# Cross attention, gated feed-forward, int8 attention and a 12-expert layer on one core: the down projection and the cross attention's values change their PSUM bank, small matmul groups move by one or two steps, and the dispatch's row numbers are computed first

### Which function is being tuned?

```python
x = x + tanh(g_xattn[0]) * attention_0(layernorm(x), ctx, ctx, gamma)      # per block, 8 heads over channels
x = x + tanh(g_ffn[0]) * ffn_0(layernorm(x))          # down(silu(gate(x)) * up(x)), fp8 weights, I = 768
x = x + tanh(g_xattn[1]) * attention_1(layernorm(x), ctx)   # 16 heads of 16, q, k, v and probabilities quantised
x = x + tanh(g_ffn[1]) * moe(layernorm(x))

def moe(x):                       # E = 12 experts, top 3, I = 640
    logits = x @ Wr + br
    top_vals, top_idx = top_k(softmax(logits), 3)
    ew = softmax(top_vals)
    for e in range(E):
        sel = top_idx == e
        w_e = sum(where(sel, ew, 0)) / max(sel.sum(), 1)
        h = relu(x @ w1[e] + b1[e]) @ w2[e] + b2[e]
        out = out + sel.any(-1) * (w_e * h)
    # then a pooled gate scales each block's out by 1 or 0.2
```

### What does the change do?

The ring of two banks takes up two more groups: `down`, between the fourth and the fifth `smax`, and `uz` (the first attention's values), after `z`. The down projection moves from step 5 to step 6 of a pass and no longer waits for the output's low parts; the query's turn moves from step 7 to 9, the queries from 9 to 10, the output projection from 10 to 11, the query's second turn from 11 to 12 and the turn for the experts from 12 to 13, with the work of the other engines that belongs to them. In the dispatch the one-hot matrices are handed over in three parts, the row numbers come before the softmaxes, the expert biases come from one matmul in place of six VectorE operations, and the route sums and the tiles' weights stand inside the expert loop, behind the first tile's hidden layer. The diff, cut to its core:

```diff
@@ -271,7 +272,8 @@
         eqt_w = view(p16f, 3456, [P, NT, E])
-        eqt_b = view(wattn_flat, 0, [P, NT, IT, E])
+        te5 = view(wattn_flat, 0, [P, NT, IT])
+        pick_b1 = view(wattn_flat, 512, [P, NT, IT])
         cT = view(cs_flat, 0, [P, T])[0:E, :]
@@ -448,9 +452,12 @@
         xring = [tbank[1], tbank[0]]
+        XUSES = ([("ffn", u) for u in range(FU)] + [("smax", u) for u in range(4)] + [("down", 0)]
+                 + [("smax", u) for u in range(4, NU)] + [("sexp", u) for u in range(NU)] + [("z", 0), ("uz", 0)])
+        assert len(XUSES) % 2 == 0
         def xbank(kind, u):
-            return xring[{"ffn": u, "smax": FU + u, "sexp": FU + NU + u, "z": FU + 2 * NU}[kind] % 2]
+            return xring[XUSES.index((kind, u)) % 2]
@@ -607,13 +614,13 @@
                             mask_q(b + 3, u, qmh, qh, q_high_masked)
-                    if s == 5 and has_b:
+                    if s == 6 and has_b:
                         root(b + 1, 2)
...
                         root(b + 3, 0)
-                    if s == 10 and not first:
+                    if s == 11 and not first:
                         root(b - 1, 3)
-                    if s == 13 and not first:
+                    if s == 14 and not first:
                         keep_rows(b - 1)
@@ -711,10 +718,15 @@
                 ring = len(banks) if banks else 2
-                if u >= ring:
-                    pe.wait_ge(max_ready, NU * n + u + 1 - ring)
-                elif banks is None:
+                if banks:
+                    if u >= ring:
+                        pe.wait_ge(max_ready, NU * n + u + 1 - ring)
+                elif u < 2:
                     pe.wait_ge(ffn_read, FU * n - 1 + u)
+                elif u == 5:
+                    pe.wait_ge(down_read, n)
+                else:
+                    pe.wait_ge(max_ready, NU * n + u - (1 if u != 4 else 0))
                 for t in range(2):
@@ -750,7 +762,7 @@
-                bank = mbank if what else xbank("z", 0)
+                bank = xbank("uz" if what else "z", 0)
                 if what == 0:
@@ -782,11 +794,14 @@
-            def ffn_down(n):
+            def ffn_down(n, shared=False):
                 pe.wait_ge(fuse_ready, n + 1)
+                if shared:
+                    pe.wait_ge(max_ready, NU * (n + 1) + 3)
+                bank = xbank("down", 0)
                 for i in range(FT):
                     for part in (fh, fl):
-                        last = mm(mbank[:, 0:D], part[:, i, :], wd[:, i, :],
+                        last = mm(bank[:, 0:D], part[:, i, :], wd[:, i, :],
                                   start=(i == 0 and part is fh), stop=(i == FT - 1 and part is fl))
@@ -856,47 +871,43 @@
                     turn_out(t)
-                if s == 5 and has_b:
+                if s == 6 and has_b:
+                    ffn_down(n, has_a)
+                if s == 8 and has_a:
                     if first:
-                        pe.wait_ge(qT_ready, 2 * b + 2)
                         pe.wait_ge(vT_ready, m + 1)
...
                         pe.wait_ge(low_ready["out"], t + 1)
-                    ffn_down(n)
-                if s == 7 and has_b:
-                    turn_x(n, 2, "q")
-                if s == 8 and has_a:
-                    pe.wait_ge(low_ready["q"], n + 1)
                     turn_max(m)
...
                         pe.wait_ge(mT_ready, m + 1)
+                    else:
+                        pe.wait_ge(low_ready["out"], t + 1)
+                    turn_x(n, 2, "q")
+                if s == 10 and has_b:
                     queries(n)
-                if s == 10 and not first:
+                if s == 11 and not first:
                     if has_b:
...
                     project(t)
-                if s == 11 and has_b:
+                if s == 12 and has_b:
                     if first:
...
                     turn_q(n, 0)
-                if s == 12 and not first:
+                if s == 13 and not first:
                     if has_b:
...
-                t, n, m = b - 1, b + 1, b + 2
+                m = b + 2
                 if s == 12 and has_a:
...
                 if s == 13 and has_a:
-                    if first:
-                        pe.wait_ge(qT_ready, 2 * n + 1)
-                    else:
-                        pe.wait_ge(low_ready["moe"], t + 1)
                     columns_a(m, 1)
@@ -1038,23 +1049,21 @@
-            pe.wait_ge(route_ready, 1)
-            for b in range(NB):
-                last = mm(obank[:, 0:2 * E], onesf[:, :], rw[:, b, :], start=(b == 0), stop=(b == NB - 1))
-            last.then_inc(route_summed, 1)
-            pe.wait_ge(hots_ready, 1)
-            for h in range(NH):
-                for jb in range(JB):
-                    last = mm(slot[1][:, 512 * h:512 * h + NT], A[:, jb, h * P:(h + 1) * P], B[:, jb, :],
-                              start=(jb == 0), stop=(jb == JB - 1))
+            pe.wait_ge(bias_picks, 1)
+            mm(tbank[0][:, 0:NT * IT], rows[0:E * IT, :], pick_b1[0:E * IT, :, :].rearrange("p t i -> p (t i)"),
+               start=True, stop=True).then_inc(bias_filled, 1)
+            for j in range(TOPK):
+                pe.wait_ge(hots_ready, j + 1)
+                for jb in range(j * NB, (j + 1) * NB):
+                    for h in range(NH):
+                        last = mm(slot[1][:, 512 * h:512 * h + NT], A[:, jb, h * P:(h + 1) * P], B[:, jb, :],
+                                  start=(jb == 0), stop=(jb == JB - 1))
             last.then_inc(ids_filled, 1)
...
                 pe.wait_ge(gathered[i % 2], 16 * NH * (i // 2 + 1))
-                if i == 0:
-                    pe.wait_ge(coef_ready, 1)
-                else:
+                if i >= 1:
                     pe.wait_ge(xT_ready, i)
@@ -1084,6 +1093,10 @@
                     pe.wait_ge(y_ready, i - 1)
+                elif i == 1:
+                    pe.wait_ge(coef_ready, 1)
+                else:
+                    pe.wait_ge(bias_tiles, 1)
                 for h in range(NH):
@@ -1096,9 +1109,15 @@
                 hidden(i)
+                if i == 0:
+                    pe.wait_ge(route_ready, 1)
+                    for b in range(NB):
+                        last = mm(tbank[1][:, 0:2 * E], onesf[:, :], rw[:, b, :], start=(b == 0), stop=(b == NB - 1))
+                    last.then_inc(route_summed, 1)
                 if i >= 1:
...
                 if i == 1:
+                    pe.wait_ge(coef_ready, 1)
                     for b in range(4):
@@ -1227,13 +1246,13 @@
                         high_out(t)
-                    if s == 7 and has_b:
-                        high(n, "q", xqh)
                     if s == 8 and has_a:
                         negate_max(m)
-                    if s == 11 and has_b:
+                    if s == 9 and has_b:
+                        high(n, "q", xqh)
+                    if s == 12 and has_b:
                         place_q(n, 0)
-                    if s == 12 and not first:
+                    if s == 13 and not first:
                         high_moe(t)
@@ -1291,9 +1310,6 @@
             fn(el[:, :, :], dl[:, :, :], ACT.Exp).then_inc(exps_ready, 1)
-            act.wait_ge(diff_ready, 2)
-            fn(ep[:, :, :], dp[:, :, :], ACT.Exp).then_inc(exps_ready, 1)
             def place_rows(i):
@@ -1325,6 +1341,8 @@
                 high_weights(0, q)
+            act.wait_ge(diff_ready, 2)
+            fn(ep[:, :, :], dp[:, :, :], ACT.Exp).then_inc(exps_ready, 1)
             act.wait_ge(bias_tiles, 1)
@@ -1443,7 +1460,7 @@
                 dve.wait_ge(uz_filled, n + 1)
-                tt(uz[:, :], mbank[:, 0:D], rz[:, :], ALU.mult).then_inc(uz_read, 1)
+                tt(uz[:, :], xbank("uz", 0)[:, 0:D], rz[:, :], ALU.mult).then_inc(uz_read, 1)
                 dve.wait_ge(uz_read, n + 1)
@@ -1472,7 +1489,7 @@
                 dve.wait_ge(down_filled, n + 1)
-                tt(yb[:, :], mbank[:, 0:D], dsb[:, :], ALU.mult).then_inc(down_read, 1)
+                tt(yb[:, :], xbank("down", 0)[:, 0:D], dsb[:, :], ALU.mult).then_inc(down_read, 1)
                 dve.wait_ge(down_read, n + 1)
@@ -1554,21 +1571,21 @@
                         low(t, "out", ol, oh, vout)
-                    if s == 5 and has_b:
+                    if s == 6 and has_b:
                         add_ffn(n)
                         stats(n, 2)
-                    if s == 6 and has_b:
+                    if s == 7 and has_b:
                         norm(n, 2)
-                    if s == 7 and has_b:
+                    if s == 9 and has_b:
                         low(n, "q", xql, xqh)
-                    if s == 9 and has_b:
+                    if s == 10 and has_b:
                         quantise_q(n)
-                    if s == 10 and not first:
+                    if s == 11 and not first:
                         add_out(t)
                         stats(t, 3)
-                    if s == 11 and not first:
```

(164 more changed lines are left out.)

### Where does the old version spend its time?

One profiled execution on the slowest core, in us unless ns is written; L12 is line 12 of the kernel. 1 busy time (PEld: TensorE's weight loads), 2 busy tenths in 40 slices (PEclk: granted clock), 3 DMA queues, 4 the chain that ended last, 5 costly groups with the idle time before them and its releaser, 6 DMA issues.

```text
span 804.7 us, 14627 instructions
## 1 busy us (share of the span) xinstructions
PE 574.3 (71%) x5091; PEld 387.9 (48%) x5091; DVE 585.7 (73%) x1231; ACT 393.0 (49%) x718; POOL 266.6 (33%) x407
## 2 busy tenths in 40 slices
PE   0783595696787876976977966552259998899934
PEld 0443443344444444443543443231248887788834
DVE  4586727868787778678687678664689999798923
ACT  0343223466356464554563565650156766677600
POOL 4000404214033142142151111110065777787540
PEclk9895578698698787786975967555569999999975
DMA  6200003434334343343343365671348889798632
GB/s 221 90 1 0 1 2 91 80 67 94 65 76 94 60 90 73 65 96 74 71 86 66 73 100 97 125 124 35 130 131 236 232 234 258 203 257 231 161 44 101
DMA packets 176408, 87.18 MB, mean 108 GB/s; under 512 B 139082, under 2 KB 168225, under 8 KB 176353
## 3 DMA queue, kind: packets, MB, share of 16 engines
q1 hardware_dynamic: 167521, 74.41, 38.0%
q0 software_dynamic: 8832, 12.06, 8.1%
HBM read 43.46 MB, written 9.44 MB: 66 GB/s over the span
## 4 chain that ended last, share of the span: by engine, by line
DVE 32%; PE 26%; issue 10%; ACT 8%; DMA 8%; POOL 7%; DVEq 7%; SPq 1%; ACTq 0%; POOLq 0%
DVE nmx L1503 8%; DVEq L1877 4%; ACT p16f L1205 4%; DMA ysum<-stage,scratch 4%; PE slot L817 3%; POOL ysum L662 3%; PE mbank L789 3%; PE slot L691 2%; DVE msb L1434 2%; PE mbank L691 2%; PE tbank L748 2%; PE tbank L745 2%; DVE rz L1440 1%; PE tbank L760 1%; ACT qT L1185 1%
## 5 line engine op out<-in xcount | busy, mean ns | idle before, releaser
L1205 ACT ACTIVATE p16f<-slot,nb,qsc 128x1024 f16<-128x1024 f32 x128 | 154.1, 1204 | 136.3 <-POOL nb L602 136.1
L1503 DVE TENSOR_REDUCE nmx<-slot 128x1 f32<-128x1024 f32 x128 | 156.2, 1220 | 54.8 <-PE slot L817 53.7
L817 PE MATMUL slot<-kT_flat,qT 128*128 128x512 bf16 x256 | 101.5, 487 | 45.2 <-ACT p16f L1205 45.0
L602 POOL TENSOR_SCALAR nb<-nmx,qsc 128x1 f32<-128x1 f32 x128 | 34.5, 270 | 261.4 <-DVE nmx L1503 249.2
L662 POOL DMA_INDIRECT ysum<-stage,scratch x46 | 78.4, 1705 | 44.3 <-DVE stage L1884 23.7
L574 POOL TENSOR_TENSOR rstd<-ve,neg_half 128x1 f32<-128x1 f32 x32 | 18.2, 568 | 150.4 <-DVE ve L1399 128.7
L828 PEld LDWEIGHTS obank<-vint,scratch 128*128 128x128 f16 x1024 | 46.9, 104 | 25.4 <-issue 9.5
L1323 ACT ACTIVATE ex_flat<-slot,scratch 128x256 f32<-128x256 f32 x115 | 55.4, 482 | 3.3 <-PE slot L691 3.3
L1301 ACT ACTIVATE stage<-obank 128x1024 f16<-128x1024 f16 x23 | 23.6, 1025 | 62.6 <-PE obank L1062 62.6
L1168 ACT ACTIVATE stage<-tbank 128x512 f32<-128x512 f32 x54 | 32.0, 598 | 43.1 <-PE tbank L748 43.0
L828 PE MATMUL obank<-vint,scratch 128*128 128x16 f16 x1024 | 47.8, 174 | 5.1 <-DMA scratch<-p16f 5.1
(11 more groups left out here) (348 smaller groups left out, 1483.0 us busy)
## 6 DMA issues: line engine op xcount, KB each, us to landing
scratch<-in_L_ffn_w_dram SPq DMA_DIRECT2D x46, 640.0 KB, 5.7
scratch<-p16f SPq DMA_TRANSPOSE x128, 3.1
cs_flat<-in_ctx_dram SPq DMA_DIRECT2D x1, 1024.0 KB, 5.9
xs<-in_x_dram SPq DMA_DIRECT2D x1, 1024.0 KB, 8.3
ysum<-scratch SPq DMA_DIRECT2D x1, 1024.0 KB, 4.5
xrows<-xr SPq DMA_DIRECT2D x8, 128.0 KB, 2.0
cs_flat<-ysum SPq DMA_DIRECT2D x2, 512.0 KB, 4.3
out_dram<-qm_flat SPq DMA_DIRECT2D x8, 128.0 KB, 1.8
```

What stands on the lines that cost most here:

```text
L602: nc.gpsimd.tensor_scalar(nb[:, s:s + 1], nmx[:, s:s + 1], qsc[:, s:s + 1], LN_P, ALU.mult, ALU.add).then_inc(bias_ready, 1)
L817: last = mm(slot[s % 2][:, t * 512:(t + 1) * 512], qT[:, s // 2, s % 2, :], kT[:, s // 2, t * 512:(t + 1) * 512], start=True, stop=True)
L1205: fn(p16[:, s % NP, :], slot[s % 2][:, :], ACT.Exp, scale=qsc[:, s:s + 1], bias=nb[:, s:s + 1], accum_out=sm[:, s:s + 1]).then_inc(exp_rea ...
L1503: nc.vector.tensor_reduce(nmx[:, s:s + 1], slot[s % 2][:, :], op=ALU.max, axis=AX.X, negate=True).then_inc(negmax_ready, 1)
```

### What were the times without the change?

| | |
|---|---|
| Median of 3 runs | 809.13 us (805.91 to 811.07) |
| The profiled execution's own time | 806.84 us |
| Its span | 804.7 us |
| TensorE matmul busy | 574.3 us, 71% |
| VectorE busy | 585.7 us, 73% |
| ScalarE busy | 393.0 us, 49% |
| GpSimd busy | 266.6 us, 33% |
| The chain that ended last, by engine | DVE 32%, PE 26%, issue 10%, ACT 8%, DMA 8%, POOL 7% |

### What was expected?

The loop was taken to share its path among VectorE, TensorE and ScalarE, the expert loop's first tile to have TensorE and VectorE nearly full. 809.1 - 8 (loop) - 4 (dispatch) = 797.1 us; predicted 797.5, range 786 to 808 us.

### Did it help?

New time over old: 1.0098, so slower.

| | before | changed |
|---|---|---|
| Median | 808.99 us (7 runs) | 816.76 us (7 runs) |
| The profiled execution's own time | 806.84 us | 817.32 us |
| Its span | 804.7 us | 815.2 us |
| TensorE matmul busy | 574.3 us | 565.3 us (69%) |
| VectorE busy | 585.7 us | 580.3 us (71%) |

The ratio of the times is 1.0098, with a 95% interval of 1.0077 to 1.0118: slower by about 7.9 us. One of the changed kernel's seven executions, of 826.99 us, was in a slower state of the chip and is left out of the ratio. No engine is busy for over 1.5 us more than before, so the loss is not added work.

The account below looks back on a forecast made before the run.

Parts of the forecast that it names:

- a quarter of the freed waits would reach the end: Attention loop: about a quarter of 34 us of waits was let reach the end, 8 us less.
- 34 us of TensorE's waits: Attention loop, 200 to 530 us: down projection 15.4, turned rows 10.3, turned maxima's weight loads 8.3 us.
- freeing the down projection earns: Attention loop: the change frees the down projection from the output chain, where it stood 15.4 us in 6 waits.
- The way named for a slower kernel: Shared banks: about 2 us a pass of TensorE waits eat both gains, about 811 us; slower by over 1% 0.09.
- The read of the row numbers: Dispatch: with one-hots in three parts, the read comes near 575.5 instead of 582.94, some 7.5 us earlier.
- The tile weights inside the first tile: Expert loop's first tile: route sums and some seven small VectorE operations now stand there; 3.5 us come back.
- the forecast 4: Dispatch: row numbers read some 7.5 us earlier, 3.5 us come back in the first tile; net 4 us less.

### Why was the prediction wrong?

**The main cause of the measured outcome is the later steps of the small groups.** Every ratio here is taken against the kernel before on the same chip. The changed kernel's is 1.0098. With every group put back into its old step, and the bank change and the dispatch's change kept, the kernel took 802.2 us, ratio 0.9924. So the later steps cost 1.7% of the time, some 14 us, give or take 3. The down projection's place among the cross maxima in the ring went back with them and is counted in. The dispatch's part alone has 0.9970, a gain of about 2.4 us, and the bank change brings this down to 0.9924, about 3.7 us more. 14 less 3.7 less 2.4 is the 7.9 us that were lost.

**The step that failed: a quarter of the freed waits would reach the end, "8 us less" in the loop.** The prediction took 34 us of TensorE's waits from the trace and let a quarter of them count. With the loop's part of the change alone the kernel took 818.7 us, some 13 us more in place of 8 less. The prediction priced what the new places free and not what they stand in front of. In the profile of the changed kernel steps 10 to 15 of a pass took 23.3 us where they had taken 19.4, which is 3.9 us more; steps 0 to 9 took only 1.9 us less.

Two places where moved work now stands ahead of something that the loop waits for were found and tried. The placing of the query, 1.18 us on ScalarE, came into step 12 ahead of the exponential for which the column sums wait; TensorE idled 1.34 us in place of 0.4, in four of six passes its clock fell before the sums were done, and step 12 went from 4.6 to 6.5 us on average. The rows' copies, 1.07 us on GpSimd, came ahead of a norm's root and of the last head's bias, and step 15 went from 1.5 to 2.4 us. With both orders put back the ratio is 1.0030 in place of 1.0098, about 5.5 of the 14 us. Put back one at a time, each step took its old length again, but the kernel's time could not be told from the changed kernel's (813.6 and 814.8 us against 816.8). In the profiles of these two kernels steps 8 and 9 ran more passes at the lower clock, which fits, but no run held the clock.

**What stays open.** The other 8.6 us, between the kernel with both orders put back (1.0030) and the one with the old steps (0.9924), were not taken apart. In one profile of each the mean passes are 56.3 and 55.6 us; steps 10, 11 and 13 keep some 1.1 us a pass, in which the sums' reads and statistics have moved together. The rest may be the clock: the kernel with both orders put back has four executions of 805 to 807 us, at a mean granted clock of 0.792 to 0.795, and six of 812 to 815 us, at 0.782 to 0.785. What makes it run in the one or the other way is not shown.

**That freeing the down projection earns was right in kind, and mis-sized.** It no longer waits for the output's low parts, 15.4 us before. Moved to step 6 it took there what it had taken in step 5: steps 5 and 6 lasted 8.4 us before and 8.1 after. With the down projection kept in step 5, on the ring, the wait for its own input took over, 12.1 us, and step 5 shrank by 0.9 us. A wait that names one releaser hides the next one behind it.

**The way named for a slower kernel was right on the waits and wrong on where the loss comes from.** It was about 2 us a pass of waits on the shared ring, and 811 us for the kernel. The waits came: 16.3 us behind maxima (8.2 before), 5.0 us behind the down projection's read and 1.5 us of the down projection's own, 14.6 us more in the five passes of the trace in which they stand, or 2.9 us a pass. They took the place of the freed 15.4 us. But they all stand in steps 4 to 7, which took 15.2 us a pass where they had taken 15.6, so they can have eaten a gain there and did not make the kernel slower than before. With the old steps the ring's waits are 8.2 us in all and steps 4 to 7 take 14.8 us, and that kernel is the fastest measured.

**The dispatch was sized well at its front.** The read of the row numbers was forecast 7.5 us earlier, and came some 7.2 us earlier against the logits. Of this 4.9 us were left at the first rectifier: the second tile's gather, which stands ahead of the first tile's hidden layer, now runs beside a weight load and takes 6.37 us in place of 2.92. That was not in the sum. The tile weights inside the first tile were put at 3.5 us; the first scaling of a tile's results comes 15.3 us behind the first rectifier where it came 13.5 us behind, so they cost 1.8 us. Alone, the dispatch's part gained 2.4 us, with an interval of 0.6 to 4.3 that holds the forecast 4. That the gather's company costs the difference was read from the traces and not tried by itself, and the rest of the 3.6 us by which the changed kernel is longer behind the first rectifier was not traced.

### What carries over to other kernels?

When small work is moved by a step, list for each engine what it now stands in front of, not only what it no longer waits for: 1.2 us of copies ahead of one exponential stood in a step that grew by 1.9 us a pass, while the two steps between which the freed group moved shrank by 0.3. Change the bank and the place in separate kernels; here the bank gained about 3.7 us and the place lost about 14. A stretch that is bound by TensorE must be compared at the same granted clock before a pass is called shorter.

### What did the runs show of the hardware?

The same two steps, with the same instructions, took 8.0, 9.1 or 10.4 us within one execution, at mean granted clocks of 0.79, 0.62 and 0.50, and the passes in which the clock stood lower differed from kernel to kernel. They took 8.0 or 9.1 us in the five passes of the changed kernel's profile and 9.0 to 10.4 us in those of the kernel with the placing put behind the exponential, an edit in another step. The kernel with both orders put back has two groups of times, 805 to 807 us and 812 to 815 us, at mean granted clocks of 0.792 to 0.795 and 0.782 to 0.785.

The second tile's last gather, 128 rows by indirect DMA, took 2.92 us in the kernel before, with no weight load beside it. In the profiles of the six kernels with the changed dispatch it took 5.84 to 6.89 us; in the changed kernel, where it took 6.37, the core's DMA moved up to 432 GB/s meanwhile.
